# A three-choice mixture of experts on one core: first tiles at fixed addresses, routing beside the tiles, results scattered to planes

## The chip, the core and the metric

The kernel runs on one core of a Trainium2 chip. TensorE (PE) multiplies matrices and has a queue of its own that loads weights and computes addresses (PEld, PEq); VectorE (DVE) and ScalarE (ACT) do arithmetic on 128 partitions; GpSimd (POOL) cuts weights early on and later issues the DMAs whose addresses come from a list of indices (a scatter or a gather); SyncE (SP) issues the other DMAs. The metric is the device time of one execution in microseconds, the median of the runs.

## The reference

Four sequences of 512 tokens with 128 features, `x` (4, 512, 128) in f32, pass eight stages, each `x = x + f(layernorm(x))`: attention to a short context and an expert or MLP stage in turn. The change is in the last, over all 2048 tokens:

```python
gate_logits = jnp.einsum('bsd,de->bse', x, Wg)              # 12 experts
topw, sel = jax.lax.top_k(gate_logits, 3)
topw = softmax(topw)
cw = jnp.einsum('bsk,bske->bse', topw, one_hot(sel, 12))
h = gelu(jnp.einsum('bsd,edh->ebsh', x, Wup) + bup[:, None, None, :])   # hidden 512
y = jnp.einsum('ebsh,ehd->ebsd', h, Wdown) + bdown[:, None, None, :]
return jnp.einsum('bse,ebsd->bsd', cw, y)
```

## The kernel before

The 2048 tokens are four batches of 512, each four tiles of 128. The stages run one after another, a0, f0 to a3, f3; each engine has its own program, written out in order, and the engines meet at semaphores. Products keep f32's precision by splitting each operand into two fp16 parts: `pairs` (L717 to L722) issues three matmuls for one product (L720 high by high, L721 low by high, L722 high by low). GpSimd cuts all expert weights early into WH and WL (`cut`, L408 to L420).

The last stage, f3, gives each token only its three experts. It runs in two halves (batches 0 and 1, then 2 and 3), each 1024 tokens and 3072 (token, choice) rows. In order:

Routing, a batch at a time. VectorE normalises (`prep`), TensorE turns the tile over and makes the logits, VectorE's `route3` finds the three largest, `weigh3` makes their weights with an exponential by ScalarE (`route_exp`), and TensorE's `count` counts the tokens that each expert has so far. `slots3` gives each row a slot, expert times 1024 plus its place among that expert's rows. ScalarE and VectorE write the row as 128 high and 128 low fp16 values (`low_rows`), 512 bytes. GpSimd scatters the rows with one indirect DMA per tile and choice, 24 a half (L435 to L444), into a DRAM table xs_d of that half, which SP filled with zeros long before (L340 to L346); a second table, ys_d, takes the results and is filled as well. `map3` then makes a list of 36 tiles (35 are used): an expert with n rows has n/128 tiles, rounded up, and the list holds each tile's first row (job_row) and the offset of its expert's weights (job_w). All four batches are routed before the first tile; the first half's rows and map are done in between.

Tiles. 35 a half, in nine groups of four (the last of three). SP's `load_rows` reads a tile's address from the list into a register with a check of its bounds (L359) and loads the tile (L360), three groups ahead; TensorE transposes a group at once (`turn`, L1063), ScalarE copies that out, and at the head of each group TensorE loads its four weight offsets into registers, with checks (L1113). Each tile is `up` (four slices of 128 hidden units, L1067 to L1077, with the bias by a matmul, L1073), Gelu by ScalarE (`hidden`, L642, L647), the split into high and low by VectorE (L1862, L1864), `down` two tiles later (L1079 to L1092), the copy out by VectorE (`result`, L1870) and a store by SP to the tile's rows of ys_d (`store_rows`, L363 to L369). The addresses of the weights' slices are sums of a register and a constant, made in TensorE's queue.

Tail. When all results of a half have landed, GpSimd gathers for each token tile and choice the 128 result rows (L445 to L453), 24 gathers a half, and VectorE adds them, each times its weight (`combine`, L1880). The first half's gathers and sums lie beside the second half's tiles. SP stores each batch of the output (L377 to L380).

The places that order the work: GpSimd does its DMAs strictly one behind another; SP reads its loads and stores in program order, three groups of loads first; VectorE's loop is a split, then the result of two tiles ago; TensorE's is up, `turn` of the next group at the second tile, then down.

## Time and profile before

| | |
|---|---|
| median of 3 runs | 949.54 us (947.42 to 950.44) |
| profiled execution, whole | 947.67 us |
| its span, first to last instruction | 945.4 us |
| PE busy | 700.9 us (74%), 5061 matmuls |
| PEld busy | 456.7 us (48%) |
| DVE busy | 670.7 us (71%) |
| ACT busy | 335.3 us (35%) |
| POOL busy | 336.2 us (36%) |
| DMA packets | 93670, 59.98 MB |
| mean granted clock of TensorE | 0.835 |

The profile is of one execution. Busy time counts an engine's instructions without register work, branches and the issuing of DMAs by SP; it is an average over stages with different limits, so the stretch that a change touches is read by itself. "PEclk" is the granted clock as a share of 2.4 GHz: 1.00 is 2.4 and 0.50 is 1.2. An engine's idle time stands with what ended it; "issue" means that the profile shows nothing that the engine waited for. A view of the page groups instructions by source line, engine and operation; the timeline gives them one by one; the windows give the busy time of each engine in a stretch. Names like `xs_d<-xh,slot` read: written, then read.

### The profile page before, as it was taken

How to read it: one execution, taken by the hardware profiler on the slowest of the kernel's cores; microseconds unless marked ns; L12 is line 12 of the kernel's file. 1: busy time of each engine (PE TensorE's matmuls, PEld its weight loads, DVE VectorE, ACT ScalarE, POOL GpSimd, SP SyncE). 2: the span in 40 equal slices, each digit the busy share in tenths (PEclk: the TensorE clock that was granted, in tenths of full speed). 3: DMA queues.
4: the chain of work that ended last, by engine and by line, in shares of the span. 5: the costliest groups of instructions: out<-in, count | busy, mean ns of one | idle time of the engine just before them, and what ended most of it. 6: DMA issues, size and time to landing. Idle time of an engine off the chain costs nothing.

```text
span 945.4 us, 17968 instructions
## 1 busy us (share of the span) xinstructions
PE 700.9 (74%) x5061; PEld 456.7 (48%) x5061; DVE 670.7 (71%) x2214; ACT 335.3 (35%) x572; POOL 336.2 (36%) x361
## 2 busy tenths in 40 slices
PE   4387756676998888887999688995238888888820
PEld 3255522233655454544664255664237766776610
DVE  6988899999787888899775687786674343334512
ACT  1133312212346464543443155542024443333300
POOL 3799999910044443443000000002763000450045
PEclk9687767788599999998996589996559998899965
DMA  4322222499980000000000000000121111231022
GB/s 133 81 69 70 74 68 67 127 290 289 290 252 1 0 0 0 0 1 1 1 1 0 1 0 1 1 0 12 50 90 60 47 46 49 77 86 52 24 67 58
DMA packets 93670, 59.98 MB, mean 63 GB/s; under 512 B 7307, under 2 KB 91427, under 8 KB 93604
## 3 DMA queue, kind: packets, MB, share of 16 engines
q1 hardware_dynamic: 90532, 52.85, 19.4%
q0 software_dynamic: 3072, 6.30, 2.3%
q8 instruction: 36, 0.59, 0.3%
q14 instruction: 30, 0.25, 0.1%
HBM read 22.30 MB, written 36.83 MB: 63 GB/s over the span
## 4 chain that ended last, share of the span: by engine, by line
PE 37%; issue 28%; POOL 16%; POOLq 8%; DVE 7%; ACT 3%; DMA 1%; SPq 0%; DVEq 0%; ACTq 0%
POOLq L414 7%; POOL hl L430 6%; PE pb L720 6%; PE pb L721 5%; POOL WH L413 4%; PE pb L722 4%; PE pb L1135 3%; PE pb L790 2%; PE pb L809 2%; PE pb L1073 2%; POOL WL L415 2%; PE pb L800 2%; PE pb L1153 2%; POOL kbd L453 2%; PE pb L1134 1%
## 5 line engine op out<-in xcount | busy, mean ns | idle before, releaser
L430 POOL TENSOR_TENSOR hl<-big,hh 128x512 f16<-128x512 f32 x72 | 83.5, 1180 | 165.7 <-ACT hh L604 165.7
L721 PE MATMUL pb<-WH,hl 128*128 (+2 forms) x632 | 140.3, 248 | 0.0
L720 PE MATMUL pb<-WH,hh 128*128 128x128 f16 (+2 forms) x352 | 81.9, 266 | 31.9 <-POOL hl L430 20.6
L443 POOL DMA_INDIRECT xs_d<-xh,slot x24 | 23.6, 984 | 221.5 <-DVE slot L1620 214.8
L1864 DVE TENSOR_TENSOR hl<-big,hl 128x512 f16<-128x512 f32 x70 | 48.5, 693 | 66.8 <-ACT hl L647 63.9
L453 POOL DMA_INDIRECT kbd<-ys_d,slot x32 | 30.7, 960 | 165.8 <-DMA ys_d<-big 156.7
L722 PE MATMUL pb<-WL,hh 128*128 128x128 f16 (+2 forms) x352 | 80.2, 261 | 0.0
L642 ACT ACTIVATE big<-pb 128x512 f32<-128x512 f32 x70 | 41.8, 596 | 93.4 <-PE pb L722 87.9
L720 PE MATMUL pb<-xh,WH 128*128 (+1 forms) x152 | 60.2, 396 | 19.1 <-DVE xl L1427 16.5
L721 PEld LDWEIGHTS pb<-WH,hl 128*128 128x128 f16 x632 | 64.6, 102 | 10.1 <-issue 5.1
L604 ACT ACTIVATE hh<-big 128x512 f16<-128x512 f32 x72 | 44.3, 630 | 59.4 <-DVE big L1805 59.4
L720 PEld LDWEIGHTS pb<-WH,hh 128*128 128x128 f16 x352 | 35.8, 102 | 59.4 <-issue 20.4
L722 PE MATMUL pb<-hl,WH 128*128 128x128 f16 x280 | 61.4, 231 | 0.0
L720 PE MATMUL pb<-hl,WH 128*128 128x128 f16 x280 | 61.3, 236 | 0.0
L721 PE MATMUL pb<-hl,WL 128*128 128x128 f16 x280 | 61.3, 231 | 0.0
L720 PE MATMUL pb<-WH,hl 128*128 x280 | 60.6, 233 | 0.1
L721 PE MATMUL pb<-xh,WL 128*128 (+1 forms) x152 | 60.0, 395 | 0.0
L722 PE MATMUL pb<-xl,WH 128*128 (+1 forms) x152 | 59.9, 394 | 0.0
L722 PE MATMUL pb<-WL,hl 128*128 x280 | 59.6, 229 | 0.0
L1805 DVE SCALAR_TENSOR_TENSOR big<-pb,big 128x512 f32<-128x512 f32 x72 | 46.5, 685 | 18.0 <-ACT big L601 14.5
L415 POOL TENSOR_TENSOR WL<-scaleds,WH 128x384 f32 x56 | 53.0, 946 | 12.0 <-issue 12.0
L493 ACT ACTIVATE big<-big 128x512 f32<-128x512 f32 x48 | 30.2, 630 | 72.6 <-DVE big L1294 72.5
(273 smaller groups left out, 1914.7 us busy)
## 6 DMA issues: line engine op xcount, KB each, us to landing
xs_d<-zeros SPq DMA_DIRECT2D x2, 6848.0 KB, 38.9
ys_d<-zeros SPq DMA_DIRECT2D x2, 6848.0 KB, 50.8
raws<-moe_w SPq DMA_DIRECT2D x56, 192.0 KB, 2.4
hh<-xs_d SPq DMA_DIRECT2D x70, 64.0 KB, 1.8
ys_d<-big SPq DMA_DIRECT2D x70, 64.0 KB
out<-X SPq DMA_DIRECT2D x4, 256.0 KB, 2.4
X<-x SPq DMA_DIRECT2D x1, 768.0 KB, 9.2
aw<-attw SPq DMA_DIRECT2D x1, 704.0 KB, 7.6
```

What stands on the lines that cost most here:

```text
L413: nc.gpsimd.tensor_tensor(WH[:, dst], raw[n], factor, ALU.mult)
L414: pool.drain()
L415: nc.gpsimd.tensor_tensor(WL[:, dst], scaled[n], WH[:, dst], ALU.subtract)\
L430: nc.gpsimd.tensor_tensor(hl[:, j, at + c, :], big[:, j, at + c, :], hh[:, j, at + c, :], ALU.subtract).then_inc(s["split"], 1)
L453: pool.indirect_dma_start(fetched[TOP3 * t + k], None, ys_d[h], at).then_inc(got[t // TILES], 16)
L604: A_(hh[:, j, at + c, :], big[:, j, at + c, :], ACT.Copy).then_inc(s["hh"], 1)
L642: A_(h_full[i % 2], pb[i % 2][:, :], ACT.Gelu, scale=1.0 / WSCALE).then_inc(s["act"], 1)
L720: mm(dst, sh, mh, start=start, stop=False)
L721: mm(dst, sl, mh, start=False, stop=False)
L722: return mm(dst, sh, ml, start=False, stop=stop)
L1805: stt(big[:, j, at + c, :], pb[2 + c][:, :], 1.0 / WSCALE, big[:, j, at + c, :], ALU.mult, ALU.mult).then_inc(s["prod"], 1)
L1864: tt(h_lo[i % 2], h_full[i % 2], h_hi[i % 2], ALU.subtract).then_inc(s["split"], 1)
```

## The change

- **Fixed addresses.** Every expert's first tile stands in the list of 35 at a fixed place (`fixed_expert`: the first two tiles, then every third), twelve in all. Its rows begin at expert times 1024, so TensorE's and SP's addresses are constants. The other 23 tiles of a half (first those that experts really need, then fillers) come from the list, which `map3` now makes for second and later tiles only (PLACES 24 in place of 36). Weight offsets are loaded four at a time, without checks (`skip_runtime_bounds_check_because`), six times a half; SP's register loads have no check either, and only the open tiles have one.
- **Weights** are stored with high and low slices side by side (WHL), so that the two addresses differ by a constant.
- **Order of routing.** Batch 0's low rows and batch 1's normalisation come in the last body of a3's VectorE work. Batches 0 and 1 are routed ahead of the tiles. Batches 2 and 3 are routed beside the first half's tiles: `route3`, `weigh3`, `slots3` and `map3` are cut into steps; VectorE runs a few after each tile (`ready`, tile numbers i - 0 and i - 8), TensorE does a batch's transposes, logits and counts behind tiles 8b - 10, 8b - 9 and 8b - 4 (b the batch), ScalarE's part lies at tiles 8b - 10 and 8b - 6.
- **Rows with a tag.** A row has 258 fp16 values, 516 bytes: high, low, and a 32-bit number that says where in the planes the result belongs. Rows of a batch are made once (row16), SP copies them three times within SBUF (`copy_rows`), and GpSimd writes the tags (`tags`), eight small instructions in all, once for two sets of rows. GpSimd scatters them as before, 24 a half. Free rows of the table hold tags that point behind the planes (`spare`).
- **Results.** ScalarE copies a group's tags out beside each turn (dest3). VectorE writes the result of a tile to a ring of four groups; GpSimd scatters the 128 rows of each tile to yp_d, which is ordered as (choice, token) (`send_result`). Behind results 12 and 17 it sends the rows of batches 2 and 3. The tables of results need no filling; xs_d gets zeros and, in a DMA of 4-byte elements, the spare tags.
- **Sums.** SP loads a batch's three planes with three plain DMAs of 256 KB (`load_planes`); no gathers are left. The first half's sums are in the last twelve tiles of the second half, the second half's behind the last tile.
- The ring of loaded groups has three places in place of four; some buffers share memory with attention buffers; some load semaphores are merged.

```diff
-PLACES = GROUP * GROUPS
-ROWS3 = E3 * SLOTS + EXTRA * P
+PLACES = 2 * E3
+ROW = 2 * P + 2
+RING = 3
+STORES = 4
+PLANES = TOP3 * SLOTS
+ROWS3 = E3 * SLOTS + E3 * P
+FILLS = ROWS3 // P
 ...
-        y_out = big[:, 0, 2, :].rearrange("p (i d) -> p i d", d=P)
+        y_out = kbd[3][:, :, :, :].rearrange("p b h k -> p (b h k)").rearrange("p (g i d) -> p g i d", i=GROUP, d=P)
 ...
+        yp_d = [nc.dram_tensor(f"yp_d{h}", (PLANES + ROWS3, P), F32, kind="Internal").ap() for h in range(HALVES)]
 ...
+        def fixed_expert(j):
+            if j < FIRST_OPEN:
+                return j
+            return j // 3 + 1 if j % 3 == 1 and j // 3 + 1 < E3 else None
+        def job_place(j):
+            return sum(fixed_expert(i) is None for i in range(j))
 ...
-            sp.wait_ge(pre["const"], 9)
+            sp.wait_ge(pre["const"], 10)
             for h in range(HALVES):
-                sp.dma_start(xs_d[h].rearrange("(p r) d -> p r d", p=P),
-                             bcast(zeros[:, :], 1, ROWS3 // P)).then_inc(ld["zero"], 16)
-                sp.dma_start(ys_d[h].rearrange("(p r) d -> p r d", p=P),
-                             bcast(zeros[:, :].bitcast(F32), 1, ROWS3 // P)).then_inc(ld["zero"], 16)
+                flat = xs_d[h].rearrange("(r p) d -> p r d", p=P)
+                sp.dma_start(flat[:, :, 0:2 * P], bcast(zeros[:, :], 1, FILLS)).then_inc(ld["zero"], 16)
+                sp.dma_start(flat[:, :, 2 * P:ROW], spare[:, :].bitcast(F16).rearrange("p (r d) -> p r d", d=2))\
 ...
+                    e = fixed_expert(j)
+                    if e is not None:
+                        at = slice(e * SLOTS, e * SLOTS + P)
+                    else:
+                        if j == FIRST_OPEN:
+                            sp.wait_ge(s["map"], h + 1)
+                        m = PLACES * h + job_place(j)
+                        _, ats = nc.values_load_multi_w_load_instructions(
+                            job_row[0:1, m:m + 1], engines=(mybir.EngineType.SP,), min_val=0, max_val=ROWS3 - P,
+                            skip_runtime_bounds_check_because="made from counts that add up to the rows of the table")
+                        at = bass.ds(ats[0], P)
+                    sp.dma_start(xsort[:, n % RING, j % GROUP, :], xs_d[h][at, :]).then_inc(xs_ld[n % RING], 16)
+            def copy_rows(b):
+                sp.wait_ge(s["xl"], b + 1)
+                if b >= HALF:
+                    sp.wait_ge(sent[0], 16 * HTILES * TOP3)
+                for k in range(TOP3):
+                    sp.dma_start(thrice[b % 2][:, :, k, 0:2 * P], row16).then_inc(ld["rows3"], 16)
+            def load_planes(b):
+                h, at = b // HALF, TILES * (b % HALF)
+                for n in range(GROUPS * h, GROUPS * (h + 1)):
+                    sp.wait_ge(y_sent[n % STORES], 16 * jobs_before(n + 1, STORES))
+                if h:
+                    sp.wait_ge(s["x"], b - 1)
+                view = yp_d[h][0:PLANES, :].rearrange("(k t p) d -> p k t d", k=TOP3, p=P)
+                for k in range(TOP3):
+                    sp.dma_start(planes[b % 2][:, k, :, :], view[:, k, at:at + TILES, :]).then_inc(got[b % 2], 16)
 ...
+            copy_rows(0)
+            copy_rows(1)
+            for n in range(HALVES * GROUPS):
+                if n == 6:
+                    copy_rows(2)
+                if n == 8:
+                    copy_rows(3)
+                load_rows(n)
+            load_planes(0)
+            load_planes(1)
+            store(0)
+            store(1)
+            load_planes(2)
+            load_planes(3)
+            store(2)
+            store(3)
 ...
+                        pool.indirect_dma_start(xs_d[h], at, thrice[b % 2][:, t, k, :], None).then_inc(sent[h], 16)
+            def send_result(i):
+                h, j = divmod(i, JOBS)
+                n = GROUPS * h + j // GROUP
+                pool.wait_ge(s["y"], i + 1)
+                if j % GROUP == 0:
+                    pool.wait_ge(s["dest"], n + 1)
+                pool.indirect_dma_start(yp_d[h], bass.IndirectOffsetOnAxis(ap=dest3[:, n, j % GROUP:j % GROUP + 1], axis=0),
+                                        y_out[:, n % STORES, j % GROUP, :], None).then_inc(y_sent[n % STORES], 16)
+            def tags(b):
+                for t in range(TILES):
+                    ins = nc.gpsimd.iota(thrice[b][:, t, :, 2 * P:ROW].bitcast(I32).rearrange("p k d -> p (k d)"),
+                                         [[SLOTS, TOP3]], base=P * (TILES * b + t), channel_multiplier=1)
+                ins.then_inc(s["tags"], 1)
+            pool.wait_ge(M["x"], BATCHES)
+            tags(0)
+            pool.wait_ge(s["tags"], 1)
+            send_rows(0)
+            pool.wait_ge(A[3]["x"], BATCHES + ROUND0[3])
+            tags(1)
+            pool.wait_ge(s["tags"], 2)
+            send_rows(1)
+            for i in range(HALVES * JOBS):
+                if i == 13:
+                    send_rows(2)
+                if i == 18:
+                    send_rows(3)
+                send_result(i)
 ...
+                    A_(dest3[:, n, 0:jobs_of(n)], xsort[:, n % RING, 0:jobs_of(n), 2 * P:ROW].bitcast(U32)
+                       .rearrange("p t d -> p (t d)"), ACT.Copy).then_inc(s["dest"], 1)
 ...
+                turned("f3", 1)
+                route_exp(3, 1)
 ...
+                        for b in (2, 3):
+                            if h == 0 and j == 8 * b - 10:
+                                turned("f3", b)
+                            if h == 0 and j == 8 * b - 6:
+                                route_exp(3, b)
 ...
+                def weights3(base, at, c):
+                    here = 2 * (base + c * P) + at
+                    return wflat[:, bass.ds(here, P)], wflat[:, bass.ds(here + P, P)]
 ...
+                    for j in range(JOBS):
+                        i, n, e = JOBS * h + j, GROUPS * h + j // GROUP, fixed_expert(j)
+                        if j % GROUP == 0:
+                            pe.wait_ge(s["xsT"], n + 1)
+                        if e is None:
+                            m = job_place(j)
+                            if m == 0:
+                                pe.wait_ge(s["map"], h + 1)
+                            if m % 4 == 0:
+                                _, ats = nc.values_load_multi_w_load_instructions(
+                                    job_w[0:1, PLACES * h + m:PLACES * h + m + 4], engines=(mybir.EngineType.PE,),
+                                    min_val=0, max_val=(E3 - 1) * 1024,
+                                    skip_runtime_bounds_check_because="the table holds min(e, E3 - 1) * 1024, e >= 0")
+                            at = ats[m % 4]
+                        else:
+                            at = e * 1024
+                        up(i, n, at)
+                        if j % GROUP == 1 and n + 1 < HALVES * GROUPS:
+                            turn(n + 1)
+                        late.append((i, at))
+                        if len(late) > 2:
+                            down(*late.pop(0))
+                        for b in (2, 3):
+                            if h == 0 and j == 8 * b - 10:
+                                turn_normal("f3", b)
+                            if h == 0 and j == 8 * b - 9:
+                                first_product("f3", b)
+                            if h == 0 and j == 8 * b - 4:
+                                count(b)
 ...
+                            prep("f0" if l == 0 else "f3", 1, *steps)
 ...
+                        if l == 3:
+                            low_rows(0)
+                            norm_free("f3", 0)
 ...
                 def result(i):
+                    h, j = divmod(i, JOBS)
+                    n = GROUPS * h + j // GROUP
                     dve.wait_ge(s["down"], i + 1)
-                    if i >= 4:
-                        dve.wait_ge(ys_st[i % 4], 16 * (i // 4))
-                    nc.vector.tensor_copy(y_out[:, i % 4, :], pb[2 + i % 2][:, 0:P]).then_inc(s["y"], 1)
+                    if n >= STORES and j % GROUP == 0:
+                        dve.wait_ge(y_sent[n % STORES], 16 * jobs_before(n - STORES + 1, STORES))
+                    nc.vector.tensor_copy(y_out[:, n % STORES, j % GROUP, :], pb[2 + i % 2][:, 0:P])\
+                        .then_inc(s["y"], 1)
 ...
+                def ready(b, j):
+                    if 0 <= j < 6:
+                        if j == 5:
+                            norm_free("f3", b - 1)
+                        prep("f3", b, *range(3 * j, min(17, 3 * j + 3)))
+                    elif j == 7:
+                        low_rows(b)
+                    elif 8 <= j < 15:
+                        route3(b, 2 * j - 16)
+                        route3(b, 2 * j - 15)
+                    elif 15 <= j < 19 and b % HALF == HALF - 1:
+                        for k in range(3 * j - 45, min(MAP3 + 1, 3 * j - 42)):
+                            map3(b // HALF, k)
+                for k in range(6, 14):
+                    route3(0, k)
+                low_rows(1)
+                for k in range(14):
+                    route3(1, k)
+                for k in range(MAP3 + 1):
+                    map3(0, k)
+                biases3()
 ...
+                    map3(0, k)
+                biases3()
                 for i in range(HALVES * JOBS):
                     split(i)
                     if i >= 2:
                         result(i - 2)
-                    at = i - JOBS - 22
-                    if 0 <= at < 2 * TOP3 * HALF and at % 2 == 0:
+                    for b in (2, 3):
+                        ready(b, i - 8 * (b - 2))
+                    if i == JOBS:
+                        dve.wait_ge(s["gate"], BATCHES)
```

## Rows read from the trace of the kernel before

**Rows 1.** Busy time by stage: stretch, length, PE PEld DVE ACT POOL, PEclk, DMA share, GB/s.
```profile
653.00:705.00 52.00, 12.21 (x79) 9.84 (x78) 36.71 (x190) 6.29 (x11) 35.21 (x36) 0.50 0.20 62
705.00:804.00 99.00, 84.91 (x967) 68.69 (x967) 40.27 (x92) 40.37 (x62) 12.09 (x12) 0.91 0.18 52
...
905.00:946.00 41.00, 0.00 (x0) 0.00 (x0) 6.89 (x24) 0.00 (x0) 22.93 (x24) 0.52 0.24 66
```

**Rows 2.** Timeline of the front: start, length us, engine, line, what [idle before, releaser].
```profile
655.63 1.17 POOL L443 DMA_INDIRECT xs_d<-xh,slot  x1 [214.51 <-DVE slot L1620]
...
685.30 0.97 POOL L443 DMA_INDIRECT xs_d<-xh,slot  x1 [0.30 <-issue]
...
688.53 15.09 SPq L360 DMA_DIRECT2D hh<-xs_d  x14
...
705.37 0.60 PE L1073 MATMUL pb<-pickup,bup 112*128 x1 [3.10 <-issue]
```

**Rows 3.** Source line L443, the row scatters.
```profile
DMA to landing us min/median/max: 2.2/2.2/2.7
```

**Rows 4.** Chain of waits in order of time: start, length us, what was waited for.
```profile
713.05 1.33 issue
...
892.02 1.46 issue
```

**Rows 5.** Busy time, windows of one tile each (the columns of Rows 1).
```profile
749.80:753.20 3.40, 3.40 (x31) 3.12 (x31) 0.89 (x2) 1.37 (x3) 0.00 (x0) 0.50 0.14 41
754.34:756.16 1.82, 1.82 (x29) 1.53 (x27) 1.32 (x3) 0.89 (x2) 0.00 (x0) 1.00 0.02 2
759.75:762.17 2.42, 2.42 (x26) 1.81 (x27) 0.00 (x0) 0.60 (x1) 0.00 (x0) 1.00 0.19 55
```

**Rows 6.** TensorE's queue at two lines: count, ns min/median/max, first and last start.
```profile
L1113 PEldq FUSED_REGOPS  x72: 146/148/169, 704.1 to 893.1; - x72
L1113 PEldq TENSOR_LOAD <-raws x18: 327/332/522, 703.5 to 891.8; - x18
...
L720 PEldq FUSED_REGOPS  x665: 46/46/88, 137.7 to 903.3; - x167
```

**Rows 7.** Timeline of the tail (the columns of Rows 2).
```profile
903.81 0.29 DVE L1870 COPY big<-pb 128x128 f32<-128x128 f32 x1 [1.38 <-PE pb L722]
...
907.29 0.95 POOL L453 DMA_INDIRECT kbd<-ys_d,slot  x1 [63.92 <-DMA ys_d<-big]
...
923.61 3.54 DVE L1880 SCALAR_TENSOR_TENSOR X<-kbd,gate,X 128x128 f32<-128x128 f32 x12 [19.51 <-DMA kbd<-ys_d,slot]
...
942.26 0.37 SPq L379 DMA_DIRECT2D out<-X  x1
```

**Rows 8.** Busy time of VectorE alone, batch 1's routing and the map.
```profile
654.55:672.75 18.20, 13.18 (x64) 0.50 0.13 44
```

**Rows 9.** Busy time, the last attention body (the columns of Rows 1).
```profile
637.10:652.80 15.70, 13.38 (x74) 10.43 (x72) 8.70 (x33) 4.76 (x10) 0.00 (x0) 0.72 0.01 1
```

**Rows 10.** Timeline of TensorE, one group's transposes.
```profile
763.31 0.61 PE L1063 MATMUL pb<-ident,hh 128*128 128x128 f16 x8
```

**Rows 11.** Groups by line: count | busy us, mean ns | idle before, releasers.
```profile
L1864 DVE TENSOR_TENSOR hl<-big,hl 128x512 f16<-128x512 f32 x70 | 48.5, 693 | 66.8 <-ACT hl L647 63.9 <-issue 1.7
...
L1870 DVE COPY big<-pb 128x128 f32<-128x128 f32 x70 | 19.8, 284 | 1.4 <-PE pb L722 1.4
L1862 DVE CAST hl<-big 128x512 f16<-128x512 f32 x35 | 15.1, 432 | 44.6 <-PE pb L722 39.5 <-issue 2.8 <-ACT big L642 2.3
```

**Rows 12.** Source line L642, the table load (the columns of Rows 6).
```profile
L642 ACT ACT_TABLE_LOAD  x1: 1283/1283/1283, 703.3 to 703.3; - x1
```

**Rows 13.** DMA issues: count, KB each, median us from issue to landing.
```profile
out<-X SPq DMA_DIRECT2D x4, 256.0 KB, 2.4
```

**Rows 14.** Timeline of SP's queue, one fill.
```profile
229.84 25.01 SPq L345 DMA_DIRECT2D ys_d<-zeros  x1
```

**Rows 15.** Source line L453, the gathers (the columns of Rows 6).
```profile
L453 POOL DMA_INDIRECT kbd<-ys_d,slot x32: 947/952/1097, 813.2 to 926.1; - x32
```

More of the change, by code:

```diff
@@ L254, in build @@
                 for j in range(2)]
-        ld = sems("ld", "first", "x0", "rows", "x", "att", "small", "const", "mlp", "m1", "m2", "bd", "zero", "stored")
+        ld = sems("ld", "first", "x0", "rows", "x", "att", "small", "const", "later", "zero", "rows3", "stored")
         ld_w = [sem(f"ld_w{i}") for i in range(2)]
@@ L274, in build @@
                     "mask", "count_mm", "slot", "map", "spread", "bup_mm", "table", "bias", "xs_mm", "xsT", "up", "act",
-                    "high", "hh", "split", "down", "y", "comb", "sent0", "sent1")
+                    "high", "hh", "split", "down", "y", "comb", "tags", "dest", "sent0", "sent1")
         sent = [F[3]["sent0"], F[3]["sent1"]]
-        xs_ld = [sem(f"f3_xs{i}") for i in range(4)]
-        ys_st = [sem(f"f3_ys{i}") for i in range(4)]
+        xs_ld = [sem(f"f3_xs{i}") for i in range(RING)]
+        y_sent = [sem(f"f3_ys{i}") for i in range(STORES)]
         got = [sem(f"f3_got{i}") for i in range(HALF)]
@@ L310, in last_stage_wait, with jobs_of, jobs_before @@
             eng.wait_ge(s, (b + 1) * k + done)
+        FIRST_OPEN = 2
+        def fixed_expert(j):
[4 more added lines that the diff above has]
+            return sum(fixed_expert(i) is None for i in range(j))
+        def jobs_of(n):
+            g = n % GROUPS
+            return min(JOBS, (g + 1) * GROUP) - g * GROUP
+        def jobs_before(n, ring):
+            return sum(jobs_of(m) for m in range(n) if m % ring == (n - 1) % ring)
         def place(e):
@@ L378, in _, with store @@
+            def store(b):
                 last_stage_wait(sp, b)
@@ L918, in moe0 @@
                 s = F[0]
[L919 to L920 removed]
+                gate_w = [(WHL[:, W_GATE // P + c, 0, :], WHL[:, W_GATE // P + c, 1, :]) for c in range(2)]
                 def count(b):
@@ L1052, in turn @@
                 def turn(n):
-                    h, g = divmod(n, GROUPS)
-                    here = min(JOBS, (g + 1) * GROUP) - g * GROUP
-                    uses = [m for m in range(n + 1) if m % 4 == n % 4]
-                    total = sum(min(JOBS, (m % GROUPS + 1) * GROUP) - (m % GROUPS) * GROUP for m in uses)
-                    pe.wait_ge(xs_ld[n % 4], 16 * total)
+                    pe.wait_ge(xs_ld[n % RING], 16 * jobs_before(n + 1, RING))
                     if n >= 2:
@@ L1268, in ahead @@
                 if stage == "f3":
-                    low_rows(0)
-                    route3(0)
+                    for k in range(6):
+                        route3(0, k)
                     return
@@ L1280, in norm_free @@
                 dve.wait_ge(s["xT_mm"], (b + r0) + 1)
+                if stage == "f3":
+                    dve.wait_ge(s["xl"], b + 1)
             def heads(l):
@@ new lines, in route3, with map3 @@
+                ins.then_inc(s[{5: "mask", 9: "gate", 13: "slot"}.get(k, "dve")], 1)
+            def map3(h, k):
+                s = F[3]
+                counts = pb[7][0:1, HTILES * E3:(HTILES + 1) * E3]
+                steps = pairs12.rearrange("p e f -> p (e f)")[:, 0:7 * E3].rearrange("p (e j) -> p e j", j=7)
+                if k == 0:
+                    dve.wait_ge(s["count_mm"], HALF * (h + 1))
+                    ins = tt(steps, bcast(counts, 2, 7), bcast(steps7, 1, E3), ALU.is_gt)
+                else:
+                    dve.wait_ge(s["dve"], PER3 * HALF * (h + 1) + MAP3 * h + k)
+                if k == 1:
+                    ins = nc.vector.reduce_sum(tilesof, steps, AX)
+                elif k == 2:
+                    ins = tt(pairs12, bcast(tilesof, 1, E3), upto, ALU.mult)
+                elif k == 3:
+                    ins = nc.vector.reduce_sum(cumul, pairs12, AX)
+                elif k == 4:
+                    ins = tt(passed, bcast(jobs, 2, E3), bcast(cumul, 1, PLACES), ALU.is_ge)
+                elif k == 5:
+                    ins = nc.vector.reduce_sum(job_e, passed, AX)
+                elif k == 6:
+                    ins = tt(passed, passed, bcast(tilesof, 1, PLACES), ALU.mult)
+                elif k == 7:
+                    ins = nc.vector.reduce_sum(job_in, passed, AX)
+                elif k == 8:
+                    ins = stt(job_in, jobs, 1.0, job_in, ALU.add, ALU.subtract)
+                elif k == 9:
+                    ins = ts_(job_in, job_in, float(P), None, ALU.mult)
+                elif k == 10:
+                    stt(job_row[:, PLACES * h:PLACES * (h + 1)], job_e, float(SLOTS), job_in, ALU.mult, ALU.add)
+                    ins = ts_(job_w[:, PLACES * h:PLACES * (h + 1)], job_e, float(E3 - 1), 1024.0, ALU.min, ALU.mult)
+                ins.then_inc(s["dve" if k < MAP3 else "map"], 1)
```

334 lines of the change are left out of this document (126 added, 208 removed).

## The prediction

> **What bounds the kernel now.** Start with the busy time by stage [rows 1]. From 653 to 705 us TensorE works 12 of 52 us, at a granted clock of 0.50 (1.2 GHz): this is the routing of the last stage, and no tile has begun. From 705 on it is busy 85 of 99 us at 0.91. From 905 to the end at 945.4 it does nothing. So the change touches three stretches with three limits: a front, 70 tiles, a tail.
>
> The front, in order of time [rows 2]: GpSimd issues 24 row scatters for the first two batches one behind another, from 655.63 to 685.30, 1.29 us apart. The first row load is issued at 688.53, behind the landing of the last scatter (2.2 us, [rows 3]) and a register load; the first tile's matmul stands at 705.37. Thus the scatters, not the counts, hold the loads back; and between loads and tile TensorE still finished routing batches 2 and 3.
>
> The tiles: the chain of waits shows a stop called "issue" at the head of each group of four; from the stop at 713.05 to that at 892.02 there are 16 groups, 11.19 us each [rows 4]; 18 groups, two of them with three tiles, make 199.2 us. Inside a group compare the stretches of [rows 5], each one tile from its first matmul to the next tile's. At 759.75 a tile takes 2.42 us for 26 matmuls with the full clock granted. At 754.34 it takes 1.82, right behind 3.4 us at 1.2 GHz. The array is not the limit, then: TensorE's queue is. It computes addresses (a fused register step of 46 ns and an add for each three matmuls), and at each group's head it loads four registers (332 ns) and checks each (148 ns for one step of it, and gaps) [rows 6]. While the array is slow the queue runs ahead, and the lead is then worked off at 1.82. That is why groups last the same at either clock.
>
> The tail: the last result is copied at 903.81; 24 gathers of 0.95 us with 0.30 between follow from 907.29, and the last batch's sums end as the last store is issued at 942.26 [rows 7].
>
> **The sum starts** from the profiled execution: span 945.4, time 947.67 (2.27 around it). The median shown is 949.54, 1.87 above; I add both at the end.
>
> **1. The front.** Batch 1's normalisation (part of the 13.2 us that one batch and the table cost VectorE [rows 8]) moves into the last attention body, which has 7.0 us of idle VectorE in 15.7 [rows 9]. The part that moves is about 5.5 us. Most of it fits; some steps stand between a row maximum and its subtraction, and batch 0's low rows come before the closing sum. I charge 0.7 us, so the scatters start at 656.4; nothing to 2 us is possible. The 24 scatters remain and still follow one another. Between the twelves GpSimd writes tags into the second set of rows: four small instructions of a kind that no row shows. None can cost less than nothing; a scatter instruction (0.97) each is the upper end, so 0 to 4 us; I take 1.9, nearer to the small operations. The last scatter then starts at 656.4 + 23 x 1.29 + 1.9 = 688.0 and lands at 690.2. SP issues four loads in 2.4 us (two now without a register load), landing 1.8 us later: 694.4. Transposes and their copy, about 1 us each at 1.2 GHz, give 696.4 for the first up matmul, against 705.4. The four register loads with checks ahead of it go, since the tile's address is a constant. Gain 9.0 (5 to 11). The map of tiles is ready about 20 us before it is wanted, so the fixed address alone brings no load forward; what helps is that batches 2 and 3 are out of TensorE's way. SP's three copies of each batch's rows (256 KB each) come while GpSimd issues the first twelve scatters; without that cover they would cost 3 to 7 us.
>
> **2. The tiles.** Of 35 tiles in a half, 12 have constant addresses and 23 open ones. Open: 2.42 as now; fixed: no register step, so the array's 1.82. If no lead carries over, 12 x 1.82 + 23 x 2.42 = 77.5 us. If the lead that the queue wins on fixed matmuls is used on the open ones, as behind the slow stretch, 35 x 1.82 = 63.7. Nothing says how far the waits let it run, so I take the middle, 70.6. Nine groups of eight transposes, 55 ns apart [rows 10], add 4.0. Register loads: six a half in place of nine, 0.33 each and a little around them without checks, 2.4 in place of some 13. Half 2: 77.0 (70 to 84).
>
> Half 1 carries the routing of batches 2 and 3 as well. TensorE: 12.2 us for three batches and a group's transposes at 1.2 GHz [rows 1], so about 4 for two at 2.4. VectorE: per tile 0.69 + 0.28 + half of 0.43 = 1.19 us [rows 11], 32 us over the 27 tiles that carry routing, and some 24 us of routing steps beside it: 56 against a pace of some 60. It fits on average but not at each tile (two batches overlap at tiles 8 to 14); I charge 4. ScalarE: an exponential twice between Gelus needs four table loads of 1.28 us [rows 12], 5.1; it has a good microsecond free a tile, so half, 2.5. The Trainium skill (ScalarE: Activation LUTs, What ACT_TABLE_LOAD costs) counts a drain with each switch, 2.66 us in all; by it the four are 10.6 and the same half 5.3, 2.8 us more than the row gives; the trace shows the load alone. The new copy of destination tags is a small ScalarE operation for a group, in that same idle time. Half 1: 77.0 + 4 + 4 + 2.5 = 87.5 (82 to 102).
>
> GpSimd's own queue in half 1: 24 scatters of rows and 35 of results at 1.28 make 75.5 us. Behind result 12 (tile 14 or 15, some 38 us in) stand twelve sends, five results and twelve sends: 30 x 1.28 = 38.4, then landing, loads, transposes, 7 us: the second half's first tile could start at 83.6, just before it is wanted at 87.5. Results held up meanwhile have 16 places. If half 1 were quicker than 82, this path would set it.
>
> Together 164.5 in place of 199.2: gain 34.7. SP's stores of results vanish; its four loads a group are ahead of use by a ring of three.
>
> **3. The tail.** The last result's scatter takes the place of its store; behind two others it lands at about 906.8 on the old scale. No gathers: three loads of 256 KB for batch 2, three for batch 3. One such transfer takes 2.4 us [rows 13]; three are 3.2 (overlapped) to 7.2 (in turn), taken as 5: 912. Twelve sums, 3.54 [rows 7]: 915.5; batch 3's loads come beneath these and its sums end at 919.2; the last store takes the 3.1 us that it took before: 922.3. From 904.6, where the loop ended, that is 17.7 in place of 40.8: gain 23.1 (18 to 26).
>
> **At no cost:** filling the tables. Two fills of 6.8 MB go, two of 4-byte tags come, 13,824 elements each. SP spent 25 us issuing a fill of as many packets, at 230 us [rows 14]; even twice that is over 300 us before the first scatter. Interleaving the weights' halves changes no count of matmuls; the weights are cut long before use.
>
> Sum: 945.4 - 9.0 - 34.7 - 23.1 = 878.6; with 2.27 and 1.87, 882.7: forecast **883 us**.
>
> **Rivals.** *The lead is never used and hand-offs bind half 1*: 84 and 102 us, 21.5 more: 904. For it: VectorE's and ScalarE's added work stands in order ahead of the next split; against: their averages fit. *The lead is used in full*: 82 and 70, tail 15: about 868. For it: the 1.82 tile; against: it came behind a stretch that gave an unusual lead. *The first tile comes no earlier* (the change does not do what its name says): the rows grow from 512 to 516 bytes; if a scatter took 0.35 us more for it, 24 of them eat the 9 us: 892. Against it, nothing ties a scatter's 0.97 us to its bytes; no row decides it.
>
> *Slower than before*: GpSimd becomes the bound. Front, half 1 and half 2 hold 24, 59 and 35 of its transfers. At t us each the end is at about 692 + 118 t, which passes 945 at t = 2.15; at 2.4 it is 975, and a time of 979. What could do it is VectorE's work beside the issuing, now in every tile. Against: of the 48 gathers 32 stand in one row, half of them issued amid tiles, and all of these lie between 947 and 1,097 ns [rows 15]. The Trainium skill (SBUF — State Buffer, SBUF: two separate sides) says that VectorE in some modes locks GpSimd out of a shared port, so that it can't write descriptors; by that rule the end is 975, and the trace does not show it. Half 1 alone is sensitive from t = 1.35 on.
>
> **Chances.** Forecast 0.60, unused lead 0.18, full lead 0.09, no earlier first tile 0.09, GpSimd 0.04. About 0.3% can be told from no change. The first four are all far below 946.7: faster 0.95; slower 0.04; within 0.01 for what lies between. The range 864 to 910 takes in the full lead and the unused one, and leaves out GpSimd's case and the outer bounds.
>
> **What would show it.** Right: the first up matmul near 696; no "issue" stop of 1.5 us at each group and tiles at 1.8 to 2.4 us; halves of 87 and 77; GpSimd issuing a result per tile at 1.28; no row of gathers, and under 20 us from the last result to the end. Wrong: scatters that take longer than 1.0 us beside VectorE; TensorE waiting at the half's border for loads; VectorE or ScalarE as what TensorE waits for in tiles 0 to 27; fills still running at 655.

## The result

The changed kernel takes 879.9 us (median of 4 runs, 878.12 to 881.65) against 949.99 us (947.42 to 950.49) before: a ratio of 0.9267, 95% interval 0.9242 to 0.9293. The forecast was 883. The profiled execution took 881.65 with a span of 879.8, so 65.6 us of span went (945.4 before).

The busy time by stage, the same columns as in [rows 1]: front, the first half up to its 34th tile, the border of the halves, the second half from its first to its last tile, the tail.

```profile
653.00:698.10 45.10, 7.48 (x48) 5.65 (x48) 15.30 (x82) 2.77 (x6) 23.88 (x28) 0.51 0.27 82
698.10:771.70 73.60, 71.56 (x935) 59.06 (x935) 53.31 (x190) 46.71 (x76) 41.00 (x40) 0.98 0.30 83
771.70:784.80 13.10, 6.23 (x63) 5.06 (x62) 2.25 (x5) 2.94 (x5) 10.23 (x10) 0.74 0.37 102
784.80:855.50 70.70, 70.67 (x950) 58.10 (x948) 43.81 (x105) 38.00 (x67) 38.77 (x39) 1.00 0.31 89
855.50:879.80 24.30, 4.47 (x55) 3.34 (x52) 10.62 (x36) 1.23 (x2) 4.91 (x5) 0.64 0.38 111
```

TensorE is now busy without a gap in the second half (70.67 of 70.70 us) and nearly so in the first; between them lies a border of 13 us in which it does 6.

The front in order of time (timeline; start, length): first and last row scatter, the tags between them, the loads, the first transposes and the first up matmul. The rows that answer are [rows 2].

```profile
659.30 1.18 POOL L510 DMA_INDIRECT xs_d<-xhl,slot  x1 [57.96 <-DVE slot L1728]
...
674.62 0.38 POOL L524 IOTA att<- 128x3 int32 x4
...
689.22 0.96 POOL L510 DMA_INDIRECT xs_d<-att,slot  x1 [0.31 <-issue]
...
691.53 13.17 SPq L402 DMA_DIRECT2D hh<-xs_d  x18
...
695.90 1.04 PE L1154 MATMUL pb<-ident,hh 128*128 128x128 f16 x8 [26.58 <-DMA hh<-xs_d]
698.14 0.58 PE L1170 MATMUL pb<-pickup,bup 112*128 112x512 f16 x1 [1.21 <-ACT hl L724]
```

Between scatters and loads nothing is left that could wait: the last scatter starts at 689.22, the loads at 691.53. The scatter keeps its price, a median of 0.96 us for a row of 516 bytes against 0.97 for one of 512; its landing has a median of 2.4 us against 2.2 [rows 3].

The border: TensorE's transposes of the second half's first group wait for rows whose loads SP issued at 775.51, behind GpSimd's last scatter of batch 3.

```profile
735.24 0.96 POOL L510 DMA_INDIRECT xs_d<-xhl,slot  x1 [0.30 <-issue]
...
773.00 1.08 POOL L510 DMA_INDIRECT xs_d<-att,slot  x1 [0.30 <-issue]
...
775.51 9.11 SPq L402 DMA_DIRECT2D hh<-xs_d  x11
...
779.93 1.03 PE L1154 MATMUL pb<-ident,hh 128*128 128x128 f16 x8 [6.87 <-DMA hh<-xs_d]
```

The tail, to be read beside [rows 7]:

```profile
861.32 0.29 DVE L1984 COPY kbd<-pb 128x128 f32<-128x128 f32 x1 [1.31 <-PE pb L817]
...
862.61 0.96 POOL L518 DMA_INDIRECT yp_d<-kbd,dest  x1 [0.30 <-issue]
865.02 1.47 SPq L420 DMA_DIRECT2D kbd<-yp_d  x3
866.84 1.77 SPq L420 DMA_DIRECT2D big<-yp_d  x3
870.20 3.49 DVE L1995 SCALAR_TENSOR_TENSOR X<-kbd,gate,X 128x128 f32<-128x128 f32 x12 [8.59 <-DMA kbd<-yp_d]
873.61 3.48 DVE L1995 SCALAR_TENSOR_TENSOR X<-big,gate,X 128x128 f32<-128x128 f32 x12
```

From the last result's copy (861.32) to the end (879.8) are 18.5 us; before, from 903.81, they were 41.6.

### The profile page after: what moved, and what is told of

The parts are those of the page before. It is cut to its first block, busy times and chain, and to the rows that moved or that the text cites. A ratio compares the mean times of both kernels' runs of the same rounds, so it can differ in the third digit from the quotient of the medians.

```text
span 879.8 us, 16837 instructions
## 1 busy us (share of the span) xinstructions
PE 675.3 (77%) x5061; PEld 438.9 (50%) x5061; DVE 664.2 (75%) x2214; ACT 342.7 (39%) x594; POOL 361.9 (41%) x392
## 4 chain that ended last, share of the span: by engine, by line
PE 34%; issue 27%; POOL 19%; POOLq 8%; DVE 6%; ACT 3%; DMA 2%; SPq 1%; DVEq 0%; ACTq 0%
POOLq L481 7%; POOL hl L497 7%; POOL WHL L480 5%; PE pb L815 4%; PE pb L816 4%; PE pb L817 3%; PE pb L1245 3%; POOL xs_d L510 3%; PE pb L885 3%; PE pb L904 2%; POOL WHL L482 2%; PE pb L1263 2%; PE pb L895 2%; PE pb L1170 2%; PE pb L1244 1%
## 5 line engine op out<-in xcount | busy, mean ns | idle before, releaser
L497 POOL TENSOR_TENSOR hl<-big,hh 128x512 f16<-128x512 f32 x72 | 83.6, 1181 | 165.8 <-ACT hh L694 165.8
L816 PE MATMUL pb<-WHL,hl 128*128 (+2 forms) x632 | 132.6, 242 | 0.0
L815 PE MATMUL pb<-WHL,hh 128*128 128x128 f16 (+2 forms) x352 | 80.6, 262 | 35.1 <-POOL hl L497 20.6
L518 POOL DMA_INDIRECT yp_d<-kbd,dest x70 | 69.7, 996 | 71.2 <-DVE kbd L1984 56.2
L1976 DVE TENSOR_TENSOR hl<-big,hl 128x512 f16<-128x512 f32 x70 | 48.7, 696 | 60.8 <-ACT hl L738 58.5
L817 PE MATMUL pb<-WHL,hh 128*128 128x128 f16 (+2 forms) x352 | 79.6, 260 | 0.0
L815 PE MATMUL pb<-xhl,WHL 128*128 (+1 forms) x152 | 60.0, 395 | 19.4 <-DVE xhl L1542 16.9
L816 PEld LDWEIGHTS pb<-WHL,hl 128*128 128x128 f16 x632 | 63.3, 100 | 9.7 <-issue 4.3
L815 PEld LDWEIGHTS pb<-WHL,hh 128*128 128x128 f16 x352 | 35.6, 101 | 61.6 <-issue 19.0
L816 PE MATMUL pb<-xhl,WHL 128*128 (+1 forms) x152 | 60.1, 396 | 0.0
L817 PE MATMUL pb<-xhl,WHL 128*128 (+1 forms) x152 | 60.0, 395 | 0.0
L482 POOL TENSOR_TENSOR WHL<-scaleds,WHL 128x384 f32 x56 | 54.1, 966 | 13.1 <-issue 13.1
L1362 DVE TENSOR_SCALAR xn<-X,mean_x,rstd_x 128x128 f32<-128x128 f32 (+1 forms) x128 | 56.1, 479 | 1.0
L885 PE MATMUL pb<-kbd,att 128*128 128x512 f32 (+1 forms) x96 | 55.0, 661 | 0.7
L816 PE MATMUL pb<-hl,WHL 128*128 128x128 f16 x280 | 55.3, 224 | 0.0
L817 PE MATMUL pb<-hl,WHL 128*128 128x128 f16 x280 | 54.8, 222 | 0.0
L815 PE MATMUL pb<-hl,WHL 128*128 128x128 f16 x280 | 54.5, 224 | 0.0
```

The lines of the kernel that those rows point to most:

```text
L482: nc.gpsimd.tensor_tensor(WHL[:, here, 1, :], parts(scaled[n]), WHL[:, here, 0, :], ALU.subtract)\
L497: nc.gpsimd.tensor_tensor(hl[:, j, at + c, :], big[:, j, at + c, :], hh[:, j, at + c, :], ALU.subtract).then_inc(s["split"], 1)
L518: pool.indirect_dma_start(yp_d[h], bass.IndirectOffsetOnAxis(ap=dest3[:, n, j % GROUP:j % GROUP + 1], axis=0), y_out[:, n % STORES, j % GR ...
L815: mm(dst, sh, mh, start=start, stop=False)
L816: mm(dst, sl, mh, start=False, stop=False)
L817: return mm(dst, sh, ml, start=False, stop=stop)
```

## The experiments

Tile times below are read from the timeline: the distance from one tile's first matmul (the up bias) to the next one's.

**The changed kernel again.**

> The changed kernel once more, beside its variants. In the first trace of it stage f2 ran with the granted clock at 0.66 from 570 to 590 us (1.00 in the kernel before), and the stages ahead of the change came out 5.1 us longer, with no edit there. If that drop falls by chance, this trace has 1.00 there, the sum of the last batch of a3 5 us earlier and a span near 875; if the change itself brings it about, the drop and the 5 us are here again.

Measured 880.37 us (876.37 to 883.25); the profiled span is 876.5. The windows of 570 to 590, first in the first trace of the changed kernel, then here (columns as in [rows 1]):

```profile
570.00:590.00 20.00, 19.50 (x75) 10.70 (x74) 10.08 (x46) 8.30 (x20) 0.00 (x0) 0.66 0.01 2
```
```profile
570.00:590.00 20.00, 17.16 (x101) 10.52 (x100) 15.13 (x71) 12.41 (x31) 0.00 (x0) 1.00 0.01 2
```

With the same program the granted clock was 0.66 in one execution and 1.00 in the other, and TensorE got through 75 instructions in place of 101. The drop is not the change's: of the nine traces of this kernel and its variants four have 0.66 in that stretch and five 1.00. It moved the start of the front by some 4 us in the first trace (first scatter at 659.30 there, at 655.1 here), so a comparison of clock times across the two kernels has to begin behind it.

**All tiles with registers, all tiles with constants, checks put back.** The edits, in this order:

```diff
                         else:
-                            at = e * 1024
+                            if e % 4 == 0:
+                                _, fix = nc.values_load_multi_w_load_instructions(job_w[...e:e + 4], ...)
+                            at = fix[e % 4]
```
```diff
-                        i, n, e = JOBS * h + j, GROUPS * h + j // GROUP, fixed_expert(j)
+                        i, n, e = JOBS * h + j, GROUPS * h + j // GROUP, j % E3
```
```diff
-                                    min_val=0, max_val=(E3 - 1) * 1024,
-                                    skip_runtime_bounds_check_because=...)
+                                    min_val=0, max_val=(E3 - 1) * 1024)
```

> TensorE takes the weight offsets of all 35 tiles of a half from registers; the twelve fixed ones come from a small table of constants, in three loads of four a half. SP's addresses stay constant. My theory, that TensorE's queue (its address arithmetic) sets the pace of an open tile: each of twelve tiles a half goes from about 1.85 to 2.42 us, and three loads a half at about 0.5 are added, so the second half takes 75 + 7 + 1.5 = 83 us from first to last up, and the first half's 7 to 8 us vanish in the 8.5 us that TensorE waits at the border: the whole is 7 to 9 us slower. Rival, that the hand-offs between TensorE, ScalarE and VectorE set the pace of 2.15 us: no tile is longer, and the whole moves by less than 2 us.

> TensorE uses constant weight offsets in all tiles (tile j of a half takes expert j mod 12), so no offset register is loaded and no address is added up; this leaves out that each open tile uses its own expert's weights. The queue as the limit: every tile at 1.82, the second half 35 x 1.82 + 9 x 0.45 = 68 us in place of 75, the whole 7 us faster; the first half's gain adds nothing, since its end waits for the second half's rows. Hand-offs as the limit: the second half stays above 73 us and the whole moves by less than 2 us.

> The bounds checks of TensorE's six register loads a half are put back, all else as changed. By the prediction's term a load of four with checks stops the queue for some 1.4 us in place of some 0.4. If a stop reaches the array each time: 6 us longer in the second half, and the whole 6 us slower. If the queue has a lead of a us or more in hand at each load, as the tiles with constant addresses ahead of it should give, less than half of it shows: 0 to 3 us.

Measured: 904.93 us (24.6 slower than the changed kernel beside it), 874.0 us (6.4 faster), 891.0 us (10.6 slower). The second half from its first to its last tile, all open, all constant, with checks:

```profile
787.00:876.30 89.30, 86.63 (x946) 65.45 (x946) 43.79 (x105) 37.82 (x67) 36.79 (x39) 1.00 0.24 68
```
```profile
784.90:850.40 65.50, 65.50 (x950) 55.60 (x948) 42.98 (x104) 38.01 (x67) 38.97 (x39) 1.00 0.32 92
```
```profile
789.30:867.50 78.20, 72.62 (x948) 58.88 (x947) 43.27 (x105) 38.33 (x67) 37.04 (x38) 1.00 0.27 78
```

The same 34 steps take 89.3, 65.5 and 78.2 us, 70.7 in the changed kernel, with full clock and the same work on VectorE and ScalarE each time. (In the kernel before they took 95.6, from 802.78 to 898.38, at a clock of 0.93; of the 24.9 that went, 18.6 came with the constant addresses.) With constants every tile takes 1.82 us and every fourth 2.27 (with the eight transposes): there the array is the limit. With registers a tile takes 2.63 on average, its share of the transposes and register loads in it. TensorE's row says busy all the same (86.63 of 89.30 us). The hand-offs, the rival in two of the expectations, set nothing. In the first half the all-open kernel's longer tiles ate the wait at the border, as expected: the interval of 10.63 us there is 2.55, so only 4 to 5 of the 24.6 us come from there.

My size for the first of them was wrong by a factor of 2 to 3: I had counted twelve tiles at 0.6 us more, 8.5 with the loads, and it was 18.6 in the second half. The open tiles too became slower, 2.57 us on average in the second half against 2.15, since the constant ones had been lending them time. If the queue sets the pace throughout, the changed kernel's 35 x 2.08 = 72.8 us are 23 open tiles at 2.63 and twelve constant ones at about 1.0 (an estimate that takes the 72.8 as given; no run times a constant tile's queue by itself); the array needs 1.82 for such a tile, and the 0.8 that the queue gains on it goes to the two open tiles behind.

The checks cost (78.2 - 70.7) / 6 = 1.25 us a load; each load shows as one tile about 1.0 us longer, and TensorE idles 5.6 us in the half (78.20 - 72.62). The queue has no us in hand there: the lead is used up already. The queue's own rows at that line, first of the changed kernel, then with the checks (count, ns min/median/max, first and last start): the loads themselves are the same.

```profile
L1214 PEldq TENSOR_LOAD <-raws x12: 327/333/522, 700.5 to 850.4; - x12
```
```profile
L1214 PEldq FUSED_REGOPS  x48: 146/148/169, 701.4 to 862.5; - x48
L1214 PEldq SEQ_ASSERT  x48: 18/18/23, 701.7 to 862.8; - x48
L1214 PEldq TENSOR_LOAD <-raws x12: 327/333/517, 700.9 to 861.3; - x12
```

In the first half the checks cost 3.2 us more up to its last tile, though it waits there anyway: result 12 comes later, and GpSimd's sends begin behind it (739.4 in place of 735.2).

**The border.**

```diff
-                if i == 18:
+                if i == 16:
                     send_rows(3)
```

> Order on GpSimd alone: the rows of batch 3 are sent behind result 15 in place of result 17. By the theory of GpSimd's queue two transfers of 1.26 us fewer stand ahead of the last row, so the wait at the border shrinks from 6.9 to about 4.4 us, unless batch 3's slots (ready at 749 us) or the ring of 16 results (result 32 needs results 16 to 19 sent, some 5 us behind the last row) take it back: the whole 0 to 2.5 us faster. If the wait is set by routing or by the loads themselves, it does not change.

Measured 877.76 us (875.41 to 881.42), 2.1 below the changed kernel's median; single runs overlap, so the trace has to tell:

```profile
778.34 1.04 PE L1154 MATMUL pb<-ident,hh 128*128 128x128 f16 x8 [4.46 <-DMA hh<-xs_d]
```

The wait is 4.46 us in place of 6.87, two transfers of 1.26 less, as GpSimd's queue has it. The larger edit takes the wait away:

```diff
                 biases3()                                    # VectorE; TensorE and ScalarE likewise
+                norm_free("f3", 1)
+                prep("f3", 2, *range(17))
+                low_rows(2)
+                for k in range(14):
+                    route3(2, k)
...
-                    for b in (2, 3):
-                        ready(b, i - 8 * (b - 2))
+                    ready(3, i)
...
+            send_rows(2)                                     # GpSimd
             for i in range(HALVES * JOBS):
                 if i == 13:
-                    send_rows(2)
-                if i == 18:
                     send_rows(3)
```

> Batch 2 is routed in the front, while GpSimd still sends the rows of batches 0 and 1, and its rows are sent ahead of the first result; batch 3 is routed eight tiles earlier and its rows are sent behind result 12. The second half's rows then lie in the table some 20 us before TensorE wants them. My theory, that TensorE's 6.9 us wait near the border is the end of GpSimd's queue (result 12, twelve sends, five results, twelve sends, landing, load): the wait goes, first to last up of the first half is 33 x 2.08 to 2.2 and no interval of 10 us is left, the whole 8 us faster. Rival, that the first half is held by its own routing work and the border would move with it: the wait goes but tiles 0 to 12 take longer by as much, or the results, held behind twelve sends, stop VectorE at the ring of 16: less than 4 us faster.

Measured 869.75 us (869.03 to 871.33; ratio to before 0.9188, 0.9133 to 0.9242), 10 us faster than the changed kernel. The transposes that waited now stand in line:

```profile
769.04 0.61 PE L1154 MATMUL pb<-ident,hh 128*128 128x128 f16 x8
```

The interval of 10.63 us at the border is 2.55, 8.1 less. The trace gains about that: from the first up to the end it takes 174.3 us, the changed kernel's two traces 181.7 and 182.6, and from a3's last sum to the first up it is 42.2 to 42.3 us in all three. The other two us of the medians lie ahead of that sum, where no edit acts and executions of one program differ (it starts at 655.8 and 651.6 in the changed kernel's two traces, at 651.2 here). Within the first half two things cancel: the tiles beside the routing came quicker with one batch less among them, the second and third slower (4.04 and 2.84 us), since SP copied batch 2's rows ahead of the second group's loads.

**Batch 1's normalisation put back.**

```diff
-                            prep("f0" if l == 0 else "f3", 1, *steps)
+                            prep("f0", 1, *steps)             # only for l == 0
...
+                norm_free("f3", 0)
+                prep("f3", 1, *range(17))
                 low_rows(1)
```

> The normalisation of batch 1 is put back behind a3's closing sum, where it was before; all else as changed. The prediction charged the move 0.7 us of later scatters. If that is right, the first scatter comes about 0.7 us earlier after the last sum but one of a3 (16.8 us in the changed kernel, from 642.5 to 659.3), the scatters of batch 1 still follow in line, since its slots are ready some 15 us later, and the whole is 0 to 1 us faster. Rival, that the moved steps fit into idle VectorE: no difference, or up to 1 us slower where the later slots of batch 1 hold GpSimd up between its twelves.

Measured 880.68 us (877.22 to 883.10), no difference. From the last a3 sum but one to the first scatter are 18.1 us (635.2 to 653.3), 18.5 in the changed kernel's second trace (636.65 to 655.1), whose clock was alike there; from first scatter to first up 39.0 and 38.7. The 16.8 us that the expectation started from belonged to a trace with a higher clock in the last body (0.93). Moving the normalisation shows neither a cost nor a gain clear of the spread (the kernel before, which has it behind the sum too, took 18.5 with a like clock): GpSimd's scatters cover it in either place.

**The best version.** Batch 2 routed in the front, with SP's copies one group later, and each plane of batch 2 waited for by itself:

```diff
-                if n == 1:
+                if n == 2:
                     copy_rows(2)
...
-                    sp.dma_start(planes[b % 2][:, k, :, :], ...).then_inc(got[b % 2], 16)
+                    sp.dma_start(planes[b % 2][:, k, :, :], ...).then_inc(xs_ld[k] if b == HALF else got[b % 2], 16)
```

> The kernel with batch 2 routed in the front, and two smaller edits. SP copies batch 2's rows behind the second group of loads in place of the first (in that kernel the second and third tile started 4.04 and 2.84 us apart, against 2.3 and 1.8 in the changed one): 2 us. Each plane of batch 2 is waited for by itself, so that its sums start behind the first plane and not behind the third: 1 to 2 us of the 18.5 us from the last result to the end. Together 2 to 4 us below 869.75 us, if the planes land in turn; if the six loads share the DMA engines so that the first lands late, only the first 2 us.

Measured 868.5 us (867.15 to 871.01; ratio to before 0.9184, 0.9131 to 0.9236), the lowest median of all, though not clear of 869.75. The medians thus show less than the 2 to 4 us expected; the trace shows 3.5 from the first up to the end (170.8 against 174.3), and 2.1 lost again ahead of a3's last sum. The first half took 74.3 us to its last tile in place of 76.9, as expected. The tail gave back most of what it won: batch 2's sums began 3.1 us behind the first load in place of 5.35, and then VectorE waited for batch 3's planes, so that the last copy to the end took 17.9 in place of 18.5.

```profile
855.24 3.63 DVE L2001 SCALAR_TENSOR_TENSOR X<-kbd,gate,X 128x128 f32<-128x128 f32 x12 [6.55 <-DMA kbd<-yp_d]
860.06 3.49 DVE L2001 SCALAR_TENSOR_TENSOR X<-big,gate,X 128x128 f32<-128x128 f32 x12 [1.20 <-DMA big<-yp_d]
```

## Why the prediction was right

The total came within 3.1 us of the median, and both ends of the kernel came as worked out. Between the ends it is in part luck: the tiles and the routing beside them were both charged too much, and two things took up the difference, the wait at the border, which the prediction named as a condition, and the way from the last tile's first matmul to the last copy, for which the sum has no term of its own.

**The front** was predicted at 40.0 us from the first scatter to the first up matmul and took 38.8 (49.7 before, from [rows 2]). The tags cost 0.38 us, and not 1.9; the scatters follow each other 1.29 us apart on average, as taken. The rival in which 516 bytes a row cost more is out: 0.958 us is the median of a scatter. The 0.7 us charged for the moved normalisation do not show clear of the spread. The fills held nothing up, as taken: SP had issued the last of them by 290 us.

**The tiles without routing** were too dear. The prediction took the middle between a lead that is lost (77.5) and one that is used in full (63.7) and came to 77.0 with transposes and loads; the second half's 35 tiles take 72.8. The rival of the full lead gave 70. What the sum did not have is that a constant tile leaves the queue in less than the array's 1.82, at about 1.0 by the estimate above: the two kinds of tile together then take what the queue takes for both, and the lead is used in the open tiles right behind (2.15 us in place of 2.57), as the all-open and all-constant kernels show. Still the half ended as forecast, 76.5 us from its first matmul to the last copy (forecast: 77.0, to an end 0.8 us behind the copy). That is luck: from the last tile's first matmul (855.49) to the last copy (861.32) it is 5.8 us, 3.7 more than one tile, and a sum of 35 tiles leaves that out.

**The routing beside the tiles** was charged 10.5 us. The first 33 steps of the halves take 73.6 us with it and 68.6 without: 5.0. TensorE is busy for 3.0 of them (71.59 us against 68.55; its own routing products and a granted clock of 0.50 in the first 3.4 us are in these), and 1.5 are two waits for rows that VectorE normalises; the rest was not taken apart. ScalarE's switches between Gelu and the exponential are in these 5.0. The row around one switch (timeline of ScalarE):

```profile
722.23 0.63 ACT L738 ACTIVATE hl<-big 128x512 f16<-128x512 f32 x1 [0.40 <-PE pb L817]
722.88 1.28 ACT L658 ACT_TABLE_LOAD   x1
724.17 0.21 ACT L658 ACTIVATE scaleds<-scaleds 128x12 f32<-128x12 f32 x1
724.40 1.28 ACT L733 ACT_TABLE_LOAD   x1
725.70 1.08 ACT L733 ACTIVATE big<-pb 128x512 f32<-128x512 f32 x2
```

The engine goes from one load to its next instruction within 0.02 us. The page of the Trainium skill that the prediction weighed (ScalarE: Activation LUTs, What ACT_TABLE_LOAD costs) counts a drain on top of each load; this trace does not show one, and the load's 1.28 us is the whole price here.

**The border** is where the first half's sum came out by luck. The prediction had the second half's rows ready 83.6 us behind the first up, just ahead of 87.5, and said that GpSimd's path would set the end if the first half were quicker than 82. It was: 73.6 for 33 tiles, and about 78 for all 35 at that pace. So GpSimd set it, TensorE waited at the border for loads, which stands in the prediction's list of signs of being wrong, and the second half's first tile began at 784.8 - 698.1 = 86.7. The two runs that move GpSimd's sends show this; that the 86.7 lies so near the predicted 87.5 is luck.

The 83.6 was 3.1 short. Result 12 was sent 35.8 us behind the first up (38 taken), the 30 transfers took 40.4 us (733.98 to 774.39; 38.4 taken), and from there to the first tile it was 10.4 (7 taken). The last is so because TensorE's program has the transposes of the next group two tiles ahead: two downs and an up of the first half stood behind the waiting transposes, 4.9 us from their start to the second half's first up (779.93 to 784.8). Behind the wait the granted clock was 0.50 for 3.6 us (columns as in [rows 1]):

```profile
779.93:783.50 3.57, 3.57 (x29) 2.98 (x30) 0.79 (x2) 1.12 (x2) 2.66 (x4) 0.50 0.49 131
```

**The tail** was predicted at 18.5 us from the last copy (903.81 to 922.3 on the old scale) and took 18.5. By pieces: the planes' loads began 3.7 us behind the last copy (3.0 taken), since the last scatter, behind two others 1.26 us apart, landed later than thought; batch 2's sums began 5.2 us behind these loads, as taken (5); the sums and the last store were 0.7 us quicker together.

**GpSimd as the bound, slower than before**, did not come: a result's scatter has a median of 0.958 us with VectorE working beside it. But 25 of the 94 transfers beside the tiles took over 1.0 us, up to 1.48, which is a sign of being wrong on the prediction's list.

```profile
L518 POOL DMA_INDIRECT yp_d<-kbd,dest x70: 952/958/1480, 706.0 to 862.6; - x70
```

The other page that the prediction weighed (the Trainium skill, SBUF — State Buffer, SBUF: two separate sides) speaks of a lock between the two engines; here the median does not show one, but single transfers do. Fifteen of the 94 began in the middle of the split's second step on VectorE (L1976), with 0.14 us or more of it left. Each was longer than 0.956 us by what was left of the step less 0.13 us, at most 0.52. Four that began within 0.05 us of the step's start kept their length, and there the step took 0.75 to 0.77 us in place of 0.69. A pair of either kind:

```profile
783.18 0.69 DVE L1976 TENSOR_TENSOR hl<-big,hl 128x512 f16<-128x512 f32 x1
783.23 1.48 POOL L518 DMA_INDIRECT yp_d<-kbd,dest  x1 [0.30 <-issue]
...
787.50 0.77 DVE L1976 TENSOR_TENSOR hl<-big,hl 128x512 f16<-128x512 f32 x1
787.55 0.96 POOL L518 DMA_INDIRECT yp_d<-kbd,dest  x1 [0.30 <-issue]
```

The second trace has ten of the first kind and five of the other. So the two engines do hold each other up here, at 0.04 us a transfer on average (0.996 for the 70 results); that VectorE's step is the cause is read from these times, and no run takes the step away. The 30 transfers ahead of the border came out 2.5 us longer together than at 1.26 each (40.4 against 37.9), more than a third of the 6.87 us that TensorE waited there.

So the change's gain of span, 65.6 us, divides into 10.9 from the last a3 sum to the first tile (53.2 to 42.3), 35.3 from there to the last copy and 23.1 in the tail, less 3.7 lost ahead of that sum, where the clock dropped in one trace and not in the other.

## What to carry to other kernels

A queue that computes addresses can be the limit while the array's row says busy; the test is a variant with constant addresses, and a constant third of the tiles was worth 18.6 us in the second half here, because it speeds the other two thirds. When one engine sends rows and results in one strict order, count its transfers between the first thing it waits for and the last thing that others want: 30 of them at 1.28 us foretold the border's place to some 3 us, and sending earlier removed it (sending faster was not tried). A sum that comes out right still has to be checked term by term: here two terms too large were made up for by a wait and by a stretch that had no term.

## What was not expected of the hardware

The granted clock in a stretch that no edit touches differed between executions of one program (0.66 and 1.00 from 570 to 590 us), which shifted the trace behind it by some 4 us. Steps of the queue that cost 46 ns by their rows [rows 6] make a tile with registers 0.7 us longer than one without (2.63, its share of the register loads in it, against 65.5 / 34 = 1.93). And a scatter on GpSimd that began within VectorE's split came out up to 0.52 us longer, which the median of 0.958 us hides.
